# A two-layer transformer kernel: order of TensorE's work between the output projection and the experts, and how the expert loop reads its expert numbers

**Trace summary.** The page is one execution under the profiler, slowest core; times in us unless marked ns, Lnnn a source line. Parts: engine busy times, 40 slices in busy tenths (PEclk is TensorE's granted clock), DMA queues, the critical chain, the costliest instruction groups (busy, mean ns, idle before and its releaser), DMA issues. The chain is left out here.

```text
span 936.0 us, 16088 instructions
## 1 busy us (share of the span) xinstructions
PE 851.0 (91%) x4769; PEld 456.2 (49%) x4770; DVE 646.8 (69%) x1542; ACT 428.7 (46%) x758; POOL 433.8 (46%) x720
## 2 busy tenths in 40 slices
PE   5988789899999999999999987796999889999995
PEld 3533223334444444444444321375744467778885
DVE  5589799888788888888887872376452734444558
ACT  2633145465666566665666667455111133333300
POOL 3322064514643436534354464205777147777810
PEclk9998598999999999999999989997899999999998
DMA  9644952201451112712111122381432035545474
GB/s 329 203 145 121 226 108 79 91 19 35 105 99 36 58 36 65 129 51 64 35 46 30 46 69 63 96 321 64 147 120 96 28 113 155 153 152 163 136 308 165
DMA packets 61731, 105.42 MB, mean 113 GB/s; under 512 B 12118, under 2 KB 45398, under 8 KB 60886
## 3 DMA queue, kind: packets, MB, share of 16 engines
q1 hardware_dynamic: 41110, 49.57, 19.5%
q0 software_dynamic: 16000, 45.70, 14.5%
q10 hardware_dynamic: 4544, 9.21, 3.2%
HBM read 60.30 MB, written 45.96 MB: 114 GB/s over the span
## 5 line engine op out<-in xcount | busy, mean ns | idle before, releaser
L1143 DVE TENSOR_REDUCE part_max<-ps_row 128x1 f32<-128x512 f32 (+3 forms) x560 | 353.7, 671 | 69.4 <-PE ps_row L1297 40.8
L1013 ACT ACTIVATE probs<-ps_st 128x1024 f32<-128x1024 f32 (+3 forms) x320 | 278.4, 896 | 204.6 <-PE ps_st L1276 203.4
L1201 PE MATMUL ps_o<-probs,v_all 128*17 128x512 f32 (+3 forms) x1280 | 149.9, 540 | 14.2 <-ACT probs L1013 8.9
L1297 PE MATMUL ps_row<-ks,qs 96*128 96x512 bf16 (+3 forms) x320 | 110.3, 379 | 12.9 <-DVE part_max L1143 9.9
L1297 PE MATMUL ps_row<-xt_ks,qs 96*128 96x512 bf16 (+3 forms) x320 | 103.1, 350 | 1.0 <-DVE part_max L1143 0.5
L1536 POOL DMA_INDIRECT yd<-moe_ys,moe_home x79 | 82.5, 1045 | 29.8 <-POOL moe_home L1530 16.2
L1276 PE MATMUL ps_st<-qs,ks 99*128 99x512 bf16 (+3 forms) x320 | 88.4, 358 | 3.6 <-DMA qs<-max_parts 3.5
L1276 PE MATMUL ps_st<-qs,xt_ks 99*128 99x512 bf16 (+3 forms) x320 | 83.9, 352 | 2.1 <-ACT probs L1013 1.3
L1566 PE MATMUL moe_ps_h<-w,moe_xs_t 128*128 x316 | 83.0, 386 | 0.0
L1297 PEld LDWEIGHTS ps_row<-ks,qs 96*128 96x128 bf16 x320 | 32.0, 100 | 95.3 <-DVE part_max L1143 56.8
L1487 DVE TENSOR_TENSOR moe_hid<-moe_ps_h,moe_act 128x128 f32<-128x128 f32 x79 | 23.1, 292 | 75.3 <-ACT moe_act L1470 75.3
(11 more groups left out here) (287 smaller groups left out, 1331.9 us busy)
## 6 DMA issues: line engine op xcount, KB each, us to landing
moe_xs<-xd SPq DMA_DIRECT2D x79, 129.0 KB
qk_parts<-probs SPq DMA_DIRECT2D x16, 384.0 KB, 3.3
qs<-qk_parts SPq DMA_DIRECT2D x96, 64.0 KB, 2.5
moe_xs<-xd POOLq DMA_DIRECT2D x47, 128.0 KB, 2.4
yd<-moe_ys POOLq DMA_DIRECT2D x47, 128.0 KB, 2.1
xd<-zeros POOLq DMA_DIRECT2D x2, 2048.0 KB, 15.5
moe_w<-in_w ACTq DMA_DIRECT2D x2, 2048.0 KB
w<-in_we SPq DMA_DIRECT2D x1, 4096.0 KB, 20.3
```

Of the source, the lines that this page charges most:

```text
L1013: act.activation(probs[:, at % NPB, :, off:CH], ps_st[at % 2][:, :, off:CH], ACT.Exp, scale=HD ** -0.5).then_inc(exp_done, 1)
L1143: dve.tensor_reduce(part_max[reduced % 2][:, h:h + k, i, j:j + 1], bank[:, 0:k * w].rearrange("p (h w) -> p h w", h=k), AX_X, ALU.max).the ...
L1201: mm = pe.matmul(ps_o[32 * q:32 * q + HD + 1, off:CH], m.v_all[:, k, g * HG + q, :], probs[:, (at + q // 2) % NPB, q % 2, off:CH], start=F ...
L1297: mm = pe.matmul(cols, qs[c][0:KROWS, h, i * P:(i + 1) * P], ks[g % 2][0:KROWS, h, j * CH:j * CH + w], start=True, stop=(j < c))
```

**Starting point.**

| what | value |
|---|---|
| time, median of 3 runs | 937.84 us (937.28 to 938.01) |
| the profiled execution | 937.78 us, span 936.0 us |
| TensorE busy | 851.0 us, 91% of the span |
| VectorE busy | 646.8 us, 69% |
| ScalarE busy | 428.7 us, 46% |
| GpSimd busy | 433.8 us, 46% |
| mean granted TensorE clock | 0.959 of full |

**Reference program.**

```python
x = x + L0_attn(xn) + L0_ffn(xn)              # ends with the product with w_o
xn = _layernorm(x)
# L1 attention: linear, with norms over the tokens
qkv = xn @ W + b
q, k, v = jnp.split(qkv, 3, axis=-1)
qn = q / jnp.linalg.norm(q, axis=1, keepdims=True)
kn = k / jnp.linalg.norm(k, axis=1, keepdims=True)
kv = jnp.sum(kn * v, axis=1, keepdims=True)
attn = qn * kv
# L1 ffn: 16 experts, the best 4 of each token, and a shared one
probs = softmax(xt @ w_router); top_w, top_i = top_k(probs, 4)
g = silu(xt @ we1[e]) * (xt @ we3[e]) * cw
moe_out = g @ we2[e]
shared = silu(xt @ ws1) * (xt @ ws3) @ ws2
x = x + attn + shared / 5 + moe_out * 4 / 5
```

**Modification.** Turns and logits are done two tiles at a time between the turns of the projection loop, from tile 0 at loop turn 9 on. What is left after the loop is laid between pieces of the gram product. Logits, ranks and counts of a chunk have other places in PSUM. The norm products use the gram banks and the logits' bank instead of the units' banks, and stand after units 0, 2 and 3. VectorE's norm work is cut in pieces between the units, and the routing of chunk 1 is moved behind the loop. The addition of bq to all of x is cut in four. In the experts' loop TensorE reads one expert number per tile, and three more at the top of each turn, where it read 20 at the top; three waits per tile, which other waits imply, are gone.

```diff
-            experts = []
-            def load_experts(j):
-                experts[:] = nc.values_load_multi_w_load_instructions(
-                    m.r["tile_e"][0:1, bass.ds(j + (EPAD - U), U + BODY)], engines=[mybir.EngineType.PE], min_val=0,
+            experts = {}
+            def experts_of(j, n):
+                return nc.values_load_multi_w_load_instructions(
+                    m.r["tile_e"][0:1, bass.ds(j + EPAD, n)], engines=[mybir.EngineType.PE], min_val=0,
                     max_val=E - 1, skip_runtime_bounds_check_because=IN_RANGE)[1]
+            def load_late(j):
+                for n, e in enumerate(experts_of(j - 3, 3)):
+                    experts[n - 3] = e
             def tick(j, u):
                 if there(j):
                     b = u % 2
+                    experts[u] = experts_of(j, 1)[0]
                     pe.wait_ge(x_in[u % U], (j - u % U) * (16 // U) + 16)
-                    if since(j, 2):
-                        pe.wait_ge(x_copied, j - 1)
...
-BEFORE_NORMS = 13
-RANKS_IN_GRAM = {0: 2, 5: 3}
+ROOT_BEFORE = 7
...
+        ps_gw, ps_sums, ps_ones = banks_g, bank_l, banks_g[0]
...
-        ab = [ps_ab, ps_t]
+        ab = [ps_t, ps_ab]
...
# DVE, in and after the loop
-                if i in (11, 15):
-                    scores_of(i // TC - 2)
-                if i in (13, 17):
-                    best_of(i // TC - 3)
-                if i == 14:
+                if i == 12:
+                    scores_of(0)
+                if i == 13:
+                    best_of(0)
+                if i == 16:
                     chunk_slots(dve, step, r, 0, ranks_ready, slots_ready)
...
+            scores_of(1)
+            best_of(1)
+            scores_of(2)
+            chunk_slots(dve, step, r, 1, ranks_ready, slots_ready)
+            best_of(2)
+            scores_of(3)
+            chunk_slots(dve, step, r, 2, ranks_ready, slots_ready)
+            best_of(3)
+            chunk_slots(dve, step, r, 3, ranks_ready, slots_ready)
...
             gated(0)
+            sums_of()
             gated(1)
+            products()
+            gated(2)
             choice_weights(dve, step, r, TOP1, TOP1 / (TOP1 + 1))
             tables = tile_tables(dve, step, r, NT1)
...
+            gated(5)
+            squares()
+            gated(6)
+            key_values()
+            gated(7)
+            inverse_norms()
+            gated(8)
+            key_values_over_norms()
+            gated(9)
+            weighted()
...
+            for n in range(12, 16):
                 gated(n)
+                moved(4 * (n - 12), 4 * (n - 11))
...
# PE
+                if i >= 10 and i % TC in (2, 3) and i < T:
+                    first = (i - 10) // TC * TC + i % TC * 2 - 4
+                    score(range(first, first + 2))
+                if i >= 9 and i % TC in (1, 2):
+                    first = (i - 9) // TC * TC + i % TC * 2 - 2
+                    turn(range(first, first + 2))
+                if i == 15:
+                    ranks(0)
+            add_gram(range(0, 2))
+            turn(range(10, 12))
+            add_gram(range(2, 3))
+            score(range(8, 10))
+            add_gram(range(3, 4))
+            score(range(10, 12))
+            add_gram(range(4, 6))
+            turn(range(12, 14))
+            add_gram(range(6, 7))
+            turn(range(14, 16))
+            add_gram(range(7, 8))
+            ranks(1)
+            score(range(12, 14))
+            add_gram(range(8, 9))
+            score(range(14, 16))
+            add_gram(range(9, 11))
+            ranks(2)
+            add_gram(range(11, 14))
+            ranks(3)
+            add_gram(range(14, 16)).then_inc(gram_done, 1)
...
+            shared(0)
+            pe.wait_ge(gram_copied, KH)
# products of gram and w
+            pe.wait_ge(slots_ready, C)
+            shared(1)
+            shared(2)
# sums with w
+            shared(3)
+            pe.wait_ge(prod_ready, 1)
# ones with prod
+            for n in range(4, len(units)):
                 shared(n)
```

More of the change, by code:

```diff
@@ L1560, in tick @@
                     b = (u - 1) % 2
-                    e = experts[U + u - 1]
                     pe.wait_ge(x_copied, j)
-                    if since(j - 1, 2):
-                        pe.wait_ge(hid_ready, j - 2)
                     for k in range(KH):
-                        mm = pe.matmul(ps_h[b][:, :], xs_t[:, b, k, :], w1[:, k, bass.ds(e, 1), :],
+                        mm = pe.matmul(ps_h[b][:, :], xs_t[:, b, k, :], w1[:, k, bass.ds(experts[u - 1], 1), :],
                                        start=(k == 0), stop=(k == KH - 1))
@@ L1571, in tick @@
                     pe.wait_ge(hid_ready, j - 1)
-                    if since(j - 2, 2):
-                        pe.wait_ge(g_copied, j - 3)
                     pe.transpose(ps_g[b][:, :], hid[:, b, :], m.ident[:, :]).then_inc(g_turned, 1)
@@ L1576, in tick @@
                     b = (u - 3) % 2
-                    e = experts[U + u - 3]
                     pe.wait_ge(g_copied, j - 2)
@@ L1580, in tick @@
                         pe.wait_ge(y_copied, j - 4)
-                    pe.matmul(ps_y[b][:, :], hid_t[:, b, :], w2[:, bass.ds(e, 1), :],
+                    pe.matmul(ps_y[b][:, :], hid_t[:, b, :], w2[:, bass.ds(experts[u - 3], 1), :],
                               start=True, stop=True).then_inc(y_done, 1)
-            rolled(pe, 3, tiles, BODY, tick, load_experts)
+            rolled(pe, 3, tiles, BODY, tick, load_late)
             pe.wait_ge(x_copied, tiles)
@@ L1643, in stage_second @@
         ps_back = [b[:, 0:D].rearrange("p (k t) -> p k t", k=KH) for b in banks_g]
-        ps_tail = [*banks_g, bank_l, ps_o[:, :, :].rearrange("p i d -> p (i d)"), *ps_t, *ps_ab][0:TAIL_FIRST // 2]
+        ps_tail = [banks_g[1]]
+        ps_gw, ps_sums, ps_ones = banks_g, bank_l, banks_g[0]
         ps_w = ps_o[:, 0, :]
         W = TC * E
-        ps_l = [bank_l[:, c * W:(c + 1) * W].rearrange("p (i e) -> p i e", e=E) for c in range(C - 1)] + [
-            ps_o[:, 1, 0:W].rearrange("p (i e) -> p i e", e=E)]
+        routed = [bank_l[:, 0:3 * W], bank_l[:, 3 * W:6 * W], ps_ab[0][:, 0:3 * W], ps_ab[1][:, 0:3 * W]]
+        ps_l = [b[:, 0:W].rearrange("p (i e) -> p i e", e=E) for b in routed]
         wo_in, turned, rec_ready = l.sem("c_wo_in"), l.sem("c_turned"), l.sem("c_rec_ready")
@@ L1661, in stage_second @@
         pool_sem, pads_ready, padded = l.sem("e_pool"), l.sem("e_pads_ready"), l.sem("e_padded")
-        tail_done, tail_added = l.sem("e_tail_done"), l.sem("e_tail_added")
+        tail_done = l.sem("e_tail_done")
         w_in, b_in, s_in = l.sem("e_w_in"), l.sem("e_b_in"), l.sem("e_s_in")
@@ L1671, in stage_second @@
         gw_done, prod_ready, norms_done = l.sem("e_gw_done"), l.sem("e_prod_ready"), l.sem("e_norms_done")
-        norms_read = l.sem("e_norms_read")
+        wq_ready = l.sem("e_wq_ready")
         square_ready, root_ready = l.sem("e_square_ready"), l.sem("e_root_ready")
         a_done, gate_ready, b_done, hid_ready = l.sem("e_a_done"), l.sem("e_gate_ready"), l.sem("e_b_done"), l.sem("e_hid_ready")
-        ab = [ps_ab, ps_t]
-        r["ps_ranks"] = [bank_l[:, (4 + c % 2) * W:(5 + c % 2) * W] for c in range(C - 1)] + [ps_o[:, 0, 0:W]]
-        r["ps_counts"] = [bank_l[:, (6 + c % 2) * W:(7 + c % 2) * W] for c in range(C - 1)] + [ps_o[:, 0, W:2 * W]]
+        ab = [ps_t, ps_ab]
+        r["ps_ranks"], r["ps_counts"] = [b[:, W:2 * W] for b in routed], [b[:, 2 * W:3 * W] for b in routed]
         block = ctx.enter_context(nc.Block())
@@ L1751, in _ @@
                     act.copy(heads_t[:, i % 2, :, :], ps_back[i % 2]).then_inc(back_copied, 1)
-                if i > TC and i % TC == 1:
-                    root_of(i // TC - 1)
[L1755 to L1758, removed]
-                if i in (11, 15):
-                    exp_of(i // TC - 2)
-                if i >= 2 * TC and i % TC == 0:
-                    copy_turned(i // TC - 2, range(TC))
+                if i >= 7 and i % TC == 3:
+                    act.wait_ge(shift_ready, i // TC)
+                    normalize(i - 7)
+                    normalize(i - 6)
+                if i >= 8 and i % TC == 0:
+                    normalize(i - 6)
+                    normalize(i - 5)
+                    copy_turned(i // TC - 2, range(2))
+                if i >= 5 and i % TC == 1:
+                    root_of(i // TC - 1)
+                if i >= 9 and i % TC == 1:
+                    copy_turned(i // TC - 2, range(2, TC))
+                if i == 12:
+                    exp_of(0)
+            exp_of(1)
             copy_turned(C - 1, range(TC))
-            exp_of(C - 2)
-            exp_of(C - 1)
+            exp_of(2)
+            exp_of(3)
             act.wait_ge(gram_done, 1)
@@ L1769, in _ @@
             for n in range(len(units)):
-                if n == BEFORE_NORMS:
+                if n == ROOT_BEFORE:
                     act.wait_ge(square_ready, 1)
```

(133 more changed lines are left out.)

**Predicted.** The prediction took TensorE to bound the kernel where the change acts, except at the hand-over and around the norm products. Its terms, 8 + 4 + 2 - 1 = 13 us, gave 924.8 us, between 918 and 931.

**After the run.** New time over old: 0.9906, so faster.

The changed kernel takes 928.50 us (median, 927.08 to 929.06); the kernel before took 937.56 us beside it. The ratio is 0.9906, with a 95% interval of 0.9885 to 0.9927: 9.1 us, or 0.94%, faster, where 924.8 us was forecast.

What follows compares the result with a forecast made beforehand.

Steps and rivals of the forecast that it cites:

- The hand-over from the projection loop to the shared units: Between projection loop and gram product: gram work fills TensorE's 5.4 us idle and some 5 us lost by clock; 8 us counted.
- Smoother turns of the projection loop: In the projection loop: turns whose two bursts now hold the others up become smoother; counted within the hand-over's 8 us.
- VectorE's ranking of the last chunks: At the gram product's end: VectorE's chain of three chunks' routing sets that end, so not all 10 us are counted.
- The units: Shared units: waits of 1.43 and 1.57 us for VectorE's norm work and most of the rest go; 4 us gained.
- The scatters: GpSimd's 64 scatters in the changed stage: begun at about the same time, still ending a few us before the stage does.
- cutting the addition up: Addition to x at the end of the units: cutting it brings nothing, as it is hidden behind the last products.
- Reading one expert number per tile: Experts' loop: reading 20 numbers costs TensorE 3.9 us over 4 turns; single reads mostly hide behind queued matmuls, gaining 2 us.
- The feared cost of a read that is not hidden: Experts' loop, strongest way to the other side: 0.4 us per tile, 32 us lost, about 957 us; slower had chance 0.05.
- later routing and small waits: Set against the gains: 1 us lost to later routing and new small waits.

**Why the direction and most terms were right, and where the sum was too large.**

**Main cause.** The kernel gained 9.1 us (937.56 to 928.50). Its arithmetic in the changed stage runs 14.8 us ahead of before (VectorE's last instruction ends at 734.54, not 749.33). Of this, 2.5 us were there before the stage began, and 12.3 us are the change's. But the experts' stage starts only 7.8 us sooner: GpSimd's 64 scatters of token rows, which had slack before, now end last, and 7.0 us are spent waiting for them. The stage is 5.3 us shorter; with 2.5 us ahead of it and 1.0 us in the experts' stage that is 8.8 us, the difference of the two spans.

**The hand-over from the projection loop to the shared units, forecast at 8 us: near, slightly high.** TensorE was busy for 3.06 of 8 us there and then ran at a granted clock of 0.77; laying gram products between the last chunks' turns and moving a ranking behind the last normalization were to give 8 us. From the stage's first transpose to the first unit it went from 72.8 to 65.6 us, 7.3 us (unrounded: 72.83 less 65.56), with the granted clock at 0.98 in the 24 us before the units. With the gram product alone put back behind the turns and logits, the first unit starts where it did before the change, at a clock of 0.78, so the laying between is what gave it; moving the ranking was not run alone. Smoother turns of the projection loop, which were counted on too, brought little: its last product ends 41.7 us after the first transpose, where it ended after 42.4, and TensorE now waits 2.8 us for VectorE in it. As was forecast, VectorE's ranking of the last chunks holds up the end of the gram product, by waits of 0.98 and 2.55 us.

**The units, forecast at 4 us: right, slightly low.** With the norm products in banks of their own, TensorE's waits for VectorE's norm work (1.26, 1.43 and 1.57 us) go. From the first unit to the last products it went from 69.65 to 64.66 us, 5.0 us. This part was not run alone.

**The scatters, forecast to begin at about the same time and still end a few us before the stage: wrong, and the step that failed.** Three things were missed. First, the stage cannot end with the last issue: in the kernel after it took 7.8 us more, and 7.3 to 7.7 us in three variants that also ended with the scatters. Second, the change makes the slots of chunk 0 later in the loop: the first scatter starts 42.5 us after the stage does, and started after 38.4 (640.58 less 598.06; 638.96 less 600.60). Third, the scatters take longer, 94.0 us from first start to last end against 91.5. Three of GpSimd's casts between scatters take 0.91 to 0.94 us and not 0.20, each while VectorE adds a quarter of bq to x. The Trainium skill, SBUF — State Buffer, under Who interferes with whom, states that a VectorE instruction with two SBUF inputs contends with a GpSimd instruction that reads SBUF; the trace agrees, as that addition reads x and bq from SBUF and the casts read from it too. So cutting the addition up, which was judged to bring nothing, did cost the scatters about 2.1 us in this trace (three casts, 0.7 us each). With the addition in one piece again the scatters of the traced run took 90.7 us, but the five timed runs, 924.93 to 932.05 us, showed no gain.

Of the three, the first alone would have cost next to nothing. In the kernel before the last scatter ended 129.9 us after the stage's start; with 7.8 us behind it that is 137.7 us, and VectorE's end in the kernel after, 136.5 us with 0.85 us behind it, is 137.3: an estimated loss of 0.4 us. The other 6.6 of the 7.0 us are the later start (4.16 us) and the longer run (2.46 us). The false premise was thus above all that the scatters begin at the same time.

That the scatters set the end was tried from both sides. Eight memsets (4.6 us) on GpSimd ahead of the last scatters make the changed kernel 4.7 us slower, 933.22 us, and leave the kernel before at 937.40 us. Putting the gram product of the changed kernel back behind the turns and logits starts the units 7.4 us later within the stage, lengthens the stage by only 1.1 us and gives 929.06 us. The same edit in a variant whose scatters start 3.2 us earlier in the stage and end before VectorE does takes it from 930.30 to 934.52 us, with the stage 6.9 us longer. That variant itself was expected at 921 to 924 us and missed it: making the slots earlier put waits of 3.77 and 3.60 us on TensorE, and VectorE ended the stage only 1.8 us sooner.

**Reading one expert number per tile, forecast at 2 us: right in sign, half the size.** TensorE's waits at the turns of the experts' loop went from 3.9 to 2.9 us over four turns, and the experts' stage from 182.86 to 181.87 us. The feared cost of a read that is not hidden, 0.4 us for each of 79 tiles, did not come: a tile still takes 1.63 us. The remaining gap per turn, 0.7 us on average (2.9 over 4) where it was 1.0, with three reads at its head in place of 20, suggests that the number of reads is not most of its price; that is not shown, as one read per tile was added and three waits per tile were taken out with it, and this part was not run alone.

**The sum.** 8 + 4 + 2 - 1 = 13 us were forecast and 9.1 measured. The stage's gross gain of 12.3 us was as foreseen (8 and 4); 7.0 us went to the wait for scatters, where 1 us had been set against later routing and small waits, and 2.5 us came from a stretch that the change does not touch. That last part is luck as far as the forecast goes: without it the result would have been near 931 us, the edge of the forecast range of 918 to 931.

**What to carry to other kernels.**

Before counting a gain on the engine that bounds a stage, work out when every other engine would let the stage end: for an engine that issues indirect transfers that is the start of the first one, plus all of them, plus the time from the last issue to the stage's real end, which has to be read where it is exposed. Here that second path ended 7 us after the first once the first was shortened. A path of this kind is moved by small things (4.2 us by the turn of a loop at its head, 0.7 us at each of three casts that ran beside an addition which was itself off the path), and a repair that delays the other path gives little: waits of 3.8 and 3.6 us on TensorE left 1.8 of the 5.3 us that earlier scatters gained.

**What the runs showed of the hardware beyond what was expected.**

From GpSimd's last scatter to its first instruction of the next stage it takes 7.3 to 7.8 us where the scatters end last (four traces), though the median time from a scatter's issue to its landing is 2.6 us and the longest 5.4 us. In the kernel after, the DMA engines move nothing from about 736 to 742.5 us. Where VectorE ends last, the step from its end takes 0.85 us in three traces and 0.53 us in that of the kernel before with the memsets. What fills the some 6 us behind the last scatter's data is open: the traces show only that GpSimd's sequencer releases the next stage.

TensorE's clock differs in code that is the same. From 556 to 563 us the granted clock was 0.52 in the profile of the kernel before and 0.76 in that with the memsets, and 1.00 in all six profiles of the kernel after and its variants:

```profile
556.00:563.00 7.00, 6.66 (x31) 1.20 (x31) 1.94 (x4) 4.49 (x6) 3.04 (x4) 0.52 0.26 75
```

```profile
556.00:563.00 7.00, 5.79 (x43) 1.30 (x43) 1.99 (x4) 6.27 (x8) 3.22 (x4) 1.00 0.24 75
```

The first line is of the kernel before and the second of the one after. Eight matmuls of 512 columns that took 1.05 us elsewhere took up to 1.91 there. The 2.5 us that the stage starts earlier arise there: the product behind this spell starts at 564.98 us in the kernel before and at 562.43 in the one after. The changed stage began at 600.3 to 600.6 us in the two profiles with the old code and at 597.0 to 598.7 in the six with the new. Whether the change causes this or it comes by chance with the program's timing was not tried.
